# Another route for the turned row maxima of the last attention, and row sums' reciprocals on GpSimd

## The chip, the core and the metric

The kernel is one program on one core of a Trainium2 chip. The core has five engines with queues of their own: TensorE (PE in the profile, with its weight load PEld), VectorE (DVE), ScalarE (ACT), GpSimd (POOL) and SyncE (SP), which here only issues DMAs. They meet at semaphores. All times are microseconds of the device; less is better.

## The reference

A batch of 2 x 1024 tokens of width 256 goes through four layers: a state space layer with an MLP, a one-head attention with an MLP, a low-rank adapter, and last an attention with 16 heads of 16 columns. The change is in that last one alone:

```python
h = _sln(hidden, w, ln_g, ln_b, Wg, bg, Wb, bb)
qkv = (h @ Wqkv.T + bqkv).reshape(B, N, num_heads, hd, 3)
...
energy = jnp.einsum('bhqd,bhkd->bhqk', q, k)
att = jax.nn.softmax(energy, axis=-1) / D ** 0.5
out = jnp.einsum('bhqk,bhkd->bhqd', att, v)
...
out = out @ Wp.T + bp
h1 = out + hidden
h2 = _sln(h1, w, ln_g, ln_b, Wg, bg, Wb, bb)
return h2 + h1
```

The softmax needs the maximum of each row of energies (one query, all 1024 keys) before the exponentials, and the row's sum behind them. All is float32; Q and K are split into a high and a low part for the energies, three products of terms stacked in 48 rows.

## The kernel before, in words

**Units and steps.** The last attention is cut into 16 units: batch (2), group of four heads (4), half of the queries (2, 512 each). A unit has eight steps, one for each tile of 128 keys (`kt` 0 to 7), so there are 128 steps (`NSTEP`). Unit m has its steps 8m to 8m + 7.

**The two passes.** In a step (line 1571 on) TensorE makes four energies of 128 keys x 512 queries, one for each head (`energy`, L1555), into a ring of three PSUM banks of PA. ScalarE takes the exponential of each (L1122). `times_v` (L1566) multiplies the exponentials of the step before with V and adds into bank 3 of PA, 32 partitions for each head; one of its columns is a constant, and gives the row sums. The maxima are found ahead by a pass of their own: `maxpass` (L1526) makes energies with the queries on the partitions in a pair of PD's banks, and VectorE reduces them over the keys (L2097), already negated. Sixteen of these (`UNIT`) give a unit's 16 columns. 26 of the 256 are done ahead of step 0 (`LEAD`), then two in each step, until none is left behind step 114.

**The turn.** Once a unit's 16 reductions are done, VectorE joins their two halves (L2100) into `NMC`, 128 queries x 16. TensorE turns that with one transpose (`turn_max`, L1544) into 16 rows of 128 queries, in a bank pair of PD. VectorE rounds it to the high part (L2107) and subtracts for the low part (L2108), both 16x128, into `NMT`. SyncE then copies the rows by four DMAs (L721) under the stacked Q terms: with rows of ones under K the energy comes out with its maximum subtracted. The turn of unit m + 1 is in step `kt` = 4 of unit m, behind `times_v`; its rows are needed when unit m + 1 begins.

**The row sums.** In `kt` = 0 of unit m ScalarE copies the finished heads of unit m - 1 out of PSUM (L1108, into UO and TG by turns). GpSimd's `heads_out` then stores the four rows of sums in DRAM (L890), loads them back as 128x16 (L892), waits for VectorE's reciprocal of them (L2114, which stands in `kt` = 5 of VectorE's program), stores it (L894), loads it spread over 32 partitions for each head (L897, four DMAs), multiplies the heads with it (L901) and sends them to XT (L905, four DMAs). This runs for units 0 to 13; the last two are turned on TensorE.

**The reload.** Q and K terms of a head group lie in one of three places. When the units 2, 4, 6, 8 and 10 begin, a group is used up and SyncE loads another in its place (L690, four DMAs of 384 KB from `qk_terms`).

**What sets the order.** The list `SCHED` gives the stages in one order for all engines; each engine issues its own part in this order and waits at semaphores. Nothing is rearranged later.

Of the kernel before, what the change touches and what calls it, by code (L numbers as in the profile page):

```python
# [14 lines left out]
P = 128  # L15
# [11 lines left out]
GH = 4  # L27
# [100 lines left out]
def turn_step(m):  # L128

    return NT * m + (UNIT - LEAD) // 2 + 1  # L130
# [3 lines left out]
SOLO = turn_step(NUNIT - 1) + 1  # L134
for j in range(QJOBS):
    SCHED += [("qk3", QJOBS + j), ("mx", EARLY)]
    EARLY += 1
    if EARLY >= UNIT + 2 and ("tm", 0) not in SCHED:
# [42 lines left out]
def act_jobs(stage, b):  # L181

    if stage in ("n0", "m", "n1", "n2", "x2", "n3"):
        return turned(b, stage)
    if stage in ("ma", "mb"):
        return turned(b, "m")[:KB] if stage == "ma" else turned(b, "m")[KB:]
    if stage == "ad":
        return [(0, "ad", b)]
    if stage in ("gg", "ba", "gr", "gc", "gk", "lr"):
        return [(b, stage)]  # L190
    if stage in ("u0", "u1"):
        b, i = divmod(b, NTILE)
# [12 lines left out]
    if stage == "qk3":
        b, j = divmod(b, QJOBS)
        k, r = divmod(j, 2 * NC)
        side, c = divmod(r, NC)
        return [(b, "qk3", side, c, k)]
    if stage == "v3":  # L210
        b, j = divmod(b, TWO)
        return [(b, "v3", j)]
    if stage in ("a1", "a2"):
        return [(b, stage)]
    if stage == "f2":
        return [(b, "f2", j) for j in range(TWO)]
    return []
# [24 lines left out]
def max_jobs(stage, n):  # L242

    if stage == "mx":
        return [("max", n)]
    if stage == "step":
        turn = [("turn", TURN[n])] if n in TURN else []
        return turn + [("max", LEAD + 2 * n + i) for i in range(2) if LEAD + 2 * n + i < NMAX]
    return [("turn", n)] if stage == "tm" else []
# [22 lines left out]
def build(nc, I, out):  # L272
# [10 lines left out]
    with ctx:  # L283
# [15 lines left out]
        with ExitStack() as rounded:  # L299
# [13 lines left out]
            NMT = at("NMT", C20, [UNIT, NPART, P])  # L313
# [33 lines left out]
        MHALF = sb("MHALF", [P, NT])  # L347
        NM = sb("NM", [P, NT])
# [181 lines left out]
        s_nmc = sem("negmax_joined")  # L530
        s_nmrow = [sem(f"negmax_rows{m % 4}") for m in range(4)]
# [60 lines left out]
        def _(sp):  # L592
# [123 lines left out]
            for m in range(NUNIT):  # L716
                gg, c = divmod(m, NC)
                sp.wait_ge(s_mred, MJ[("turn", m)] + 1)
                for jj in range(JJ):
                    for s in range(NPART):  # L720
                        sp.dma_start(QS[KSTK + s:P:HROW, slot(gg), jj, c * HALF:(c + 1) * HALF].bitcast(F32),  # L721
                                     NMT[jj * NROW * TPC:(jj + 1) * NROW * TPC, s, :].bitcast(F32)
                                     ).then_inc(s_nmrow[m % 4], 16)
                if c == 0 and gg >= 1 and gg + 2 < B * NG:
                    stack(gg + 3)
# [10 lines left out]
        def _(po):  # L736
            po.memset(CTX[:, :, :], 0.0).then_inc(s_ctxz, 1)
            po.memset(ident[:, :], 0.0).then_inc(s_const, 1)
            po.memset(MHALF[:, :], -0.5).then_inc(s_const, 1)
            po.memset(HIDC[:, :, :], 0.0).then_inc(s_hidz, 1)  # L740
# [143 lines left out]

            def heads_out(m):
# [6 lines left out]
                po.dma_start(RS, SUMD.rearrange("j (a x) -> (j a) x", x=UNIT)).then_inc(s_sumin, 16)  # L892
                po.wait_ge(s_recip, m + 1)
# [8 lines left out]
                po.wait_ge(s_hn, m + 1)  # L902
                for j in range(GH):
# [4 lines left out]
            def step(n):  # L908
                m, kt = divmod(n, NT)
                if n == 0:  # L910
                    for b in range(B):
                        po.wait_ge(s_xn, (NORMED[("f2", b)] + 1) * NC)
                        for t in range(NT):
                            prebias(b, t, BC[:, BP3, :])
                if kt == 0 and 1 <= m < NUNIT - 1:
# [5 lines left out]
                 "f2": normed("f2", 1e-5), "qk3": qk3, "step": step, "end": normed("end", 1e-5)})  # L921
# [3 lines left out]
        def _(act):  # L925
# [177 lines left out]

            def copy_heads_out(m):
# [5 lines left out]
            def step(n):  # L1110
# [6 lines left out]
                for j in range(GH):  # L1117
                    if j == 3 and kt == 0 and m >= 1:
                        copy_heads_out(m - 1)
                    e = n * GH + j  # L1120
                    act.wait_ge(s_efull, e + 1)
                    act.activation(PB[:, n % 2, j, :], PA[:, e % NEB, :], ACT.Exp).then_inc(s_exp3, 1)  # L1122
                if n == NSTEP - 1:
# [8 lines left out]
                 "g": g, "qk3": qk3, "step": step})  # L1132
# [4 lines left out]
        def _(pe):  # L1137
# [403 lines left out]
            def turn_max(m):  # L1541
                pe.wait_ge(s_nmc, m + 1)
                o = pair_bank("turn", m)
                pe.transpose(PD[0:UNIT, o, 0:P], NMC[:, :], ident[:, :]).then_inc(s_mfull, 1)  # L1544

            def energy(step, j):
# [4 lines left out]
                e = step * GH + j  # L1551
                if e >= NEB:
                    pe.wait_ge(s_exp3, e - NEB + 1)
                rows = slice(h * HROW, h * HROW + KFULL)
# [15 lines left out]
            def step(n):  # L1570
# [27 lines left out]
                if n == SOLO - 1:  # L1598
                    hold["d"] = lambda: pe.wait_ge(s_mred, len(MJ))
# [39 lines left out]
            def p3(part):  # L1639
# [11 lines left out]
                 "n3": turn("n3", lambda b: XN[:, b], "f2"), "qk3": qk3, "v3": v3, "mx": maxpass, "tm": turn_max,  # L1651
# [5 lines left out]
        def _(ve):  # L1657
# [433 lines left out]
            def reduce_max(n):  # L2091
# [10 lines left out]
            def turned_max(m):  # L2102

                o = PD[0:UNIT, pair_bank("turn", m), 0:P]
                if m >= 1:
                    nmrow_in(ve, m - 1)
# [3 lines left out]
            def row_reciprocals(m):  # L2110
                ve.wait_ge(s_sumin, 16 * (m + 1))
                if m >= 1:
                    ve.wait_ge(s_recout, 16 * m)
                ve.reciprocal(RSR, RS).then_inc(s_recip, 1)  # L2114

            def step(n):
                m, kt = divmod(n, NT)
                for tag, x in max_jobs("step", n):
                    (turned_max if tag == "turn" else reduce_max)(x)
                if kt == 5 and 1 <= m < NUNIT - 1:  # L2120
                    row_reciprocals(m - 1)
# [40 lines left out]
            def end_sum(part):  # L2162
                b, h = divmod(part, NC)
                ve.wait_ge(s_rstd, NORM[("end", b)] * NC + h + 1)
                for t in range(h * TPC, (h + 1) * TPC):
# [12 lines left out]
                 "tm": turned_max, "step": step, "hd": heads_turned, "hx": heads_back, "p3": p3, "st": last_stats, "ea": end_scaled, "eb": end_sum})  # L2178
# [61 lines left out]
```

## Time and profile before

| what | us |
|---|---|
| median of 3 runs | 873.48 |
| lowest, highest | 872.41, 874.89 |
| span of the profiled execution | 872.2 |
| PE busy | 829.4 (95%) |
| DVE busy | 680.4 (78%) |
| ACT busy | 459.2 (53%) |
| POOL busy | 227.2 (26%) |

The profiled execution is told by its span alone; the median of the timed runs is 1.3 above it. The last attention's steps fill the stretch from about 505 to 855 us. The busy shares are means over all stages; for the change those of this stretch count. A busy PE is not PE at its peak, since its matmuls are pipelined and their ends are modelled.

### The profile page before, as it was taken

Reading aid. Unit: us, or ns where it says so; the run is one execution under the profiler, and the core shown is the slowest. Engines: PE = TensorE matmul, PEld = TensorE weight load, DVE = VectorE, ACT = ScalarE, POOL = GpSimd, SP = SyncE. Lnnn points to the kernel's source line nnn. Section 1 sums busy time; section 2 is a strip of 40 time slices with the busy share of each in tenths; the row PEclk is TensorE's granted clock in tenths of the full one; section 3 lists DMA queues with packets and bytes.
Section 4 is the critical chain, followed back from the end, with each engine's and each line's share of the span. In section 5 each row is a group of like instructions: output and inputs, shape, how many; then the busy total and the mean of one; then the engine's idle time right before and its main releaser. Section 6 shows DMA issues by size and latency. Waiting matters only on the chain.

```text
span 872.2 us, 13436 instructions
## 1 busy us (share of the span) xinstructions
PE 829.4 (95%) x5042; PEld 526.0 (60%) x5042; DVE 680.4 (78%) x1160; ACT 459.2 (53%) x840; POOL 227.2 (26%) x377
## 2 busy tenths in 40 slices
PE   5999999999999999999989989999999999999993
PEld 3667888988998998887835433343334333433342
DVE  7998667778558578647458979999999999999377
ACT  4746232143432443333232168878887888888760
POOL 4433512203003003112012620333333333333411
PEclk9999999999999999999989989999999999999998
DMA  8613132110000000000696600505050515000102
GB/s 310 260 50 98 49 99 99 49 53 1 1 1 1 2 1 1 1 1 1 183 212 152 255 1 3 94 21 93 21 94 21 93 22 99 23 25 21 27 25 73
DMA packets 29379, 57.40 MB, mean 66 GB/s; under 512 B 7228, under 2 KB 15152, under 8 KB 29314
## 3 DMA queue, kind: packets, MB, share of 16 engines
q1 hardware_dynamic: 22596, 44.40, 19.5%
q0 software_dynamic: 6720, 12.15, 4.8%
q8 instruction: 40, 0.66, 0.3%
q14 instruction: 23, 0.19, 0.1%
HBM read 39.26 MB, written 14.91 MB: 62 GB/s over the span
## 4 chain that ended last, share of the span: by engine, by line
PE 81%; DVE 11%; ACT 4%; issue 2%; DMA 1%; POOL 1%; SPq 0%; DVEq 0%; ACTq 0%
PE PA L1555 15%; PE PA L1566 14%; PE PD L1342 10%; PE PA L1320 8%; PE PD L1526 6%; PE PA L1431 5%; PE PD L1400 4%; PE PA L1268 3%; PE PA L1387 3%; PE PA L1261 2%; DVE NMX L2097 1%; PE PD L1624 1%; PE PA L1501 1%; PE PA L1421 1%; ACT R L1122 1%
## 5 line engine op out<-in xcount | busy, mean ns | idle before, releaser
L2097 DVE TENSOR_REDUCE NMX<-PD 128x2 f32<-128x1024 f32 x256 | 302.1, 1221 | 23.6 <-PE PD L1526 19.1
L1122 ACT ACTIVATE R<-PA 128x512 f32<-128x512 f32 x512 | 267.0, 603 | 70.2 <-PE PA L1555 68.5
L1555 PE MATMUL PA<-STKR 50*128 50x512 f32 x512 | 184.1, 450 | 3.8 <-ACT R L1122 2.7
L1555 PEld LDWEIGHTS PA<-STKR 50*128 50x128 f32 x512 | 82.3, 186 | 151.4 <-ACT R L1122 140.8
L1526 PE MATMUL PD<-STKR 48*128 48x512 f32 x512 | 148.4, 452 | 2.3 <-DVE NMX L2097 2.3
L1058 ACT ACTIVATE R<-PA,VEC 128x512 f32<-128x512 f32 x64 | 43.8, 687 | 104.1 <-PE PA L1320 91.6
L1342 PE MATMUL PD<-WHR,HSR 128*128 128x256 f32 x512 | 95.4, 286 | 0.5 <-DVE HSR L1942 0.5
L1342 PEld LDWEIGHTS PD<-WHR,HSR 128*128 128x128 f32 x512 | 82.1, 191 | 6.1 <-issue 2.0
L1320 PE MATMUL PA<-XSR,WHR 128*128 128x512 f32 x256 | 81.2, 398 | 3.8 <-issue 2.0
L1526 PEld LDWEIGHTS PD<-STKR 48*128 48x128 f32 x512 | 61.0, 186 | 28.1 <-DVE NMX L2097 13.8
L1941 DVE CAST HSR<-R 128x512 fp32r<-128x512 f32 x64 | 28.4, 444 | 57.8 <-ACT R L1058 57.8
L1342 PE MATMUL PD<-WLR,HSR 128*128 128x256 f32 x256 | 72.4, 283 | 0.0
L1566 PE MATMUL PA<-R 128*32 128x512 f32 x512 | 69.1, 612 | 0.0
L1566 PE MATMUL PA<-R,W 128*32 128x512 f32 x512 | 68.2, 605 | 0.0
L1320 PEld LDWEIGHTS PA<-XSR,WHR 128*128 128x128 f32 x256 | 45.2, 189 | 14.6 <-issue 7.5
L1942 DVE TENSOR_TENSOR HSR<-R,HSR 128x512 fp32r<-128x512 f32 x64 | 51.8, 809 | 2.2
L790 POOL TENSOR_TENSOR X<-X,BC 128x256 f32<-128x256 f32 x48 | 35.2, 754 | 60.4 <-DVE HSR L1942 48.7
L1320 PE MATMUL PA<-XSR,WLR 128*128 128x512 f32 x128 | 49.9, 390 | 0.0
L1342 PEld LDWEIGHTS PD<-WLR,HSR 128*128 128x128 f32 x256 | 48.9, 191 | 0.0
L1431 PE MATMUL PA<-VR,PTR 128*128 128x256 f32 x384 | 48.3, 284 | 0.0
L1431 PEld LDWEIGHTS PA<-VR,PTR 128*128 128x128 f32 x384 | 47.4, 192 | 0.6
L1070 ACT ACTIVATE R<-PD,NMS 128x1024 f32<-128x1024 f32 x16 | 17.8, 1115 | 54.1 <-DVE NMS L2014 53.9
(301 smaller groups left out, 1216.9 us busy)
## 6 DMA issues: line engine op xcount, KB each, us to landing
STKR<-qk_terms SPq DMA_DIRECT2D x32, 384.0 KB, 8.6
R<-in_l_w SPq DMA_DIRECT2D x8, 1024.0 KB, 5.1
W<-in_w SPq DMA_DIRECT2D x4, 1024.0 KB, 10.2
qk_terms<-PARTS SPq DMA_DIRECT2D x8, 512.0 KB, 3.7
qk_terms<-PARTS POOLq DMA_DIRECT2D x8, 512.0 KB, 3.4
S<-row_reciprocals POOLq DMA_DIRECT2D x56, 64.0 KB, 2.1
X<-in_x SPq DMA_DIRECT2D x4, 512.0 KB, 9.7
qk_terms<-PARTS SPq DMA_DIRECT2D x8, 256.0 KB, 4.6
```

The source lines that it names most:

```text
L790: i = po.tensor_tensor(x, x, row, ALU.add)
L1058: act.activation(dst, bank(b, tag, c, f_), func, bias=vec(bias, f_)).then_inc(s_aev, 1)
L1122: act.activation(PB[:, n % 2, j, :], PA[:, e % NEB, :], ACT.Exp).then_inc(s_exp3, 1)
L1320: m = pe.matmul(o, parts[w][:, k, f_ * P:(f_ + 1) * P], XS[:, c, x, k, :], start=(n == 0), stop=(n == len(terms) - 1))
L1342: m = pe.matmul(PD[:, (n + t) % 4, 0:D], HS[:, x, f_, t * P:(t + 1) * P], parts[w][:, f_, :], start=(f_ == 0 and (w, x) == TERMS[0]), stop ...
L1400: m = pe.matmul(PDF[:, t % 2, c * HALF:(c + 1) * HALF], QT[q][:, k, t * P:(t + 1) * P], KT[x][:, k, c * HALF:(c + 1) * HALF], start=(n == ...
L1431: m = pe.matmul(o[:, 0:D], PTR[:, x, t % NTURN, kt * P:(kt + 1) * P], V[v][:, kt, :], start=(n == 0), stop=(n == len(terms) - 1))
L1526: i = pe.matmul(PD[:, o + h, :], QS[rows, slot(gg), jj, q0:q0 + P], KS[rows, slot(gg), jj, kc * HALF:(kc + 1) * HALF], start=True, stop=True)
L1555: pe.matmul(PA[:, e % NEB, :], KS[rows, slot(gg), jj, kt * P:(kt + 1) * P], QS[rows, slot(gg), jj, c * HALF:(c + 1) * HALF], start=True, s ...
L1566: i = pe.matmul(PA[32 * j:32 * j + 32, 3, :], VP[b][:, kt, g_ * GH + j, :], PB[:, step % 2, j, :], start=(kt == 0), stop=(kt == NT - 1))
L1942: ve.tensor_tensor(lo, src, hi, ALU.subtract).then_inc(s_split, 1)
L2097: ve.tensor_reduce(out, PD[:, o:o + NROW, :], axis=AX_X, op=ALU.max, negate=True).then_inc(s_mred, 1)
```

## The change

The maxima are now split in two before the transpose, not behind it. Behind the join on VectorE, ScalarE copies `NMC` into the left half of a new tile `NMP`, which rounds it (`max_high`, in the step ahead of the turn, before its fourth exponential). GpSimd subtracts this from `NMC` for the right half (`max_low`). One transpose turns both halves, 128x32 into 32x128. It goes into the bank of PA that energy 0 of the same step had, ahead of `times_v`, so it waits for exponential 0, and energy 3, which uses that bank next, waits for its copy to `NMT`. This copy is one ScalarE operation (`max_turned`). The turn is one step later, in `kt` = 5. For unit 0 the three parts are stages of their own ("th", "tm"). VectorE's two operations on the turned maxima are gone.

GpSimd also takes the reciprocals: `heads_out` itself raises the sums to the power -1, with a tile of -1 as exponents, where it waited for VectorE. `max_low` of unit m + 2 stands in `heads_out(m)`, between the product with the reciprocals and the stores to XT; that of unit 1 stands in step 0, that of unit 0 among the stores of Q and K parts.

```diff
 def turn_step(m):
-    return NT * m + (UNIT - LEAD) // 2 + 1
+    return NT * m + (UNIT - LEAD) // 2 + 2
...
-            NMT = at("NMT", C20, [UNIT, NPART, P])
+            NMT = at("NMT", C20, [NPART * UNIT, P])
...
+        MONE = sb("MONE", [P, UNIT])
+        NMP = sb("NMP", [P, NPART * UNIT], F32R)
...
@@ sync
-                sp.wait_ge(s_mred, MJ[("turn", m)] + 1)
+                if m:
+                    sp.wait_ge(s_nmt, m)
+                else:
+                    evacuated(sp, 0, "tm")
...
@@ gpsimd
+            def max_low(m):
+                po.wait_ge(s_nmh, m + 1)
+                po.tensor_tensor(NMP[:, UNIT:].bitcast(F32), NMC[:, :], NMP[:, 0:UNIT].bitcast(F32), ALU.subtract
+                                 ).then_inc(s_nml, 1)
...
                 po.dma_start(RS, SUMD.rearrange("j (a x) -> (j a) x", x=UNIT)).then_inc(s_sumin, 16)
+                po.wait_ge(s_sumin, 16 * (m + 1))
+                po.tensor_tensor(RSR, RS, MONE[:, :], ALU.pow).then_inc(s_recip, 1)
                 po.wait_ge(s_recip, m + 1)
...
                 po.wait_ge(s_hn, m + 1)
+                if m + 2 < NUNIT:
+                    max_low(m + 2)
                 for j in range(GH):
...
@@ scalar
+            def max_high(m):
+                act.wait_ge(s_nmc, m + 1)
+                act.activation(NMP[:, 0:UNIT], NMC[:, :], ACT.Copy).then_inc(s_nmh, 1)
...
+            def max_turned(n):
+                m = TURN[n]
+                act.wait_ge(s_nmf, m)
+                nmrow_in(act, m - 1)
+                act.activation(NMT[:, :], PA[0:NPART * UNIT, (n * GH) % NEB, 0:P], ACT.Copy).then_inc(s_nmt, 1)
...
+                    if j == 3 and n in TURN:
+                        max_turned(n)
+                    if j == 3 and n + 1 in TURN:
+                        max_high(TURN[n + 1])
...
@@ tensor
-            def turn_max(m):
-                pe.wait_ge(s_nmc, m + 1)
-                o = pair_bank("turn", m)
-                pe.transpose(PD[0:UNIT, o, 0:P], NMC[:, :], ident[:, :]).then_inc(s_mfull, 1)
+            def turn_max(m, o):
+                pe.wait_ge(s_nml, m + 1)
+                return pe.transpose(o[0:NPART * UNIT, 0:P], NMP[:, :].bitcast(F32), ident[:, :])
...
+            def turn_in_step(n):
+                e = n * GH
+                pe.wait_ge(s_exp3, e + 1)
+                turn_max(TURN[n], PA[:, e % NEB, :]).then_inc(s_nmf, 1)
...
+                if j == 3 and step in TURN:
+                    pe.wait_ge(s_nmt, TURN[step])
...
                 energy(n, 2)
+                if n in TURN:
+                    turn_in_step(n)
                 if n >= 1:
                     times_v(n - 1)
-                if n in TURN:
-                    turn_max(TURN[n])
                 energy(n, 3)
...
@@ vector
+                    if m:
+                        ve.wait_ge(s_nml, m)
                     ve.tensor_tensor(NMC[:, :], NMX[:, m % 2, 0, :], NMX[:, m % 2, 1, :], ALU.min).then_inc(s_nmc, 1)
...
-                link(ve.tensor_copy(NMT[:, 0, :], o))
-                ve.tensor_tensor(NMT[:, 1, :], o, NMT[:, 0, :], ALU.subtract).then_inc(s_mred, 1)
...
-                ve.wait_ge(s_sumin, 16 * (m + 1))
-                if m >= 1:
-                    ve.wait_ge(s_recout, 16 * m)
-                ve.reciprocal(RSR, RS).then_inc(s_recip, 1)
```

The order of TensorE around the turn of unit 1, before the change, in the step `kt` = 4 of unit 0. PD<-STKR is a pass for the maxima, PA<-STKR an energy, PA<-R a part of `times_v`, and `probs3_ready` counts the exponentials:

```order
L1555 MATMUL PA<-STKR 128x512 [waits probs3_ready]
L1566 MATMUL PA<-R 32x512 [waits probs3_ready]
L1566 MATMUL PA<-R 32x512 x3
L1544 MATMUL PD<-ident,NMC 16x128 [waits maxpass_reduced,negmax_joined]
L1555 MATMUL PA<-STKR 128x512 [waits probs3_ready]
```

And of the change, in `kt` = 5 of unit 0:

```order
L1607 MATMUL PA<-STKR 128x512 [waits probs3_ready]
L1585 MATMUL PA<-ident,NMP 32x128 [waits negmax_low_ready,probs3_ready]
L1618 MATMUL PA<-R 32x512 [waits probs3_ready]
L1618 MATMUL PA<-R 32x512 x3
L1607 MATMUL PA<-STKR 128x512 [waits probs3_ready,negmax_turned_copied]
```

The transpose moved from behind `times_v` to ahead of it and a step later, and its wait is now for GpSimd's low part (`negmax_low_ready`) in place of VectorE's join.

The order of GpSimd in `heads_out` of unit 0, before the change. UO holds the copied heads, C the sums and their reciprocals, S the spread reciprocals and the product:

```order
L890 DMA row_sums<-UO 4x512 [waits heads_out_copied]
L892 DMA C<-row_sums 128x16 [waits row_sums_stored]
L894 DMA row_reciprocals<-C 128x16 [waits reciprocals_ready]
L897 DMA S<-row_reciprocals 32x512 [waits reciprocals_stored]
L897 DMA S<-row_reciprocals 32x512 x3
L901 TENSOR_TENSOR S<-UO,S 128x512 [waits reciprocals_spread]
L905 DMA XT<-S 16x512 [waits heads_out_normed]
```

And of the change, for the same unit:

```order
L907 DMA row_sums<-UO 4x512 [waits heads_out_copied]
L909 DMA C<-row_sums 128x16 [waits row_sums_stored]
L911 TENSOR_TENSOR C<-C,MONE 128x16 [waits row_sums_spread]
L913 DMA row_reciprocals<-C 128x16 [waits reciprocals_ready]
L916 DMA S<-row_reciprocals 32x512 [waits reciprocals_stored]
L916 DMA S<-row_reciprocals 32x512 x3
L920 TENSOR_TENSOR S<-UO,S 128x512 [waits reciprocals_spread]
L899 TENSOR_TENSOR NMP<-NMC,NMP 128x16 [waits negmax_high_ready,heads_out_normed]
L926 DMA XT<-S 16x512 x4
```

Two operations came in: the power (L911) behind the load of the sums, and the low part of unit 2's maxima (L899) behind the product.

## Rows read from the trace of the kernel before

**Rows 1.** The page's part 1 of the kernel before: busy us (share), instructions

```profile
PE 829.4 (95%) x5042; PEld 526.0 (60%) x5042; DVE 680.4 (78%) x1160; ACT 459.2 (53%) x840; POOL 227.2 (26%) x377
```

**Rows 2.** Chain of waits, 600 to 625: start us, us, engine, tile, line

```profile
603.97 0.21 PE PD L1544
...
608.38 0.99 PE PA L1566 x8
...
610.99 0.99 PE PA L1566 x8
...
614.66 0.60 ACT UO L1108
...
615.80 0.50 PE PA L1555
```

**Rows 3.** Timeline of all engines, 600 to 632: start, us, engine, line, operation [idle before]

```profile
604.33 0.27 DVE L2107 CAST NMT<-PD 16x128 fp32r<-16x128 f32 x1
...
609.84 2.07 ACT L1122 ACTIVATE R<-PA 128x512 f32<-128x512 f32 x4 [0.54 <-PE PA L1555]
...
612.68 2.36 DVE L2097 TENSOR_REDUCE NMX<-PD 128x2 f32<-128x1024 f32 x2 [0.25 <-PE PD L1526]
```

**Rows 4.** Timeline of ScalarE: copies of the heads of units 0 and 1

```profile
530.05 0.60 ACT L1108 ACTIVATE UO<-PA 128x512 f32<-128x512 f32 x1
...
551.19 0.60 ACT L1108 ACTIVATE TG<-PA 128x512 f32<-128x512 f32 x1
```

**Rows 5.** Timeline of GpSimd: the row sums' round trips

```profile
530.94 0.61 POOL L890 DMA_DIRECT2D row_sums<-UO  x1 [23.93 <-ACT UO L1108]
532.94 0.59 POOL L892 DMA_DIRECT2D C<-row_sums  x1 [1.39 <-DMA row_sums<-UO]
...
564.57 0.57 POOL L892 DMA_DIRECT2D C<-row_sums  x1 [7.79 <-DMA row_sums<-TG]
...
610.41 0.55 POOL L894 DMA_DIRECT2D row_reciprocals<-C  x1 [2.53 <-DVE C L2114]
...
617.88 1.97 POOL L905 DMA_DIRECT2D XT<-S  x4 [0.29 <-POOL S L901]
```

**Rows 6.** DMA issues, 560 to 760: count, KB each, median us to landing

```profile
C<-row_sums POOLq DMA_DIRECT2D x10, 8.0 KB, 1.9
...
row_sums<-UO POOLq DMA_DIRECT2D x5, 8.0 KB, 1.7
row_sums<-TG POOLq DMA_DIRECT2D x4, 8.0 KB, 8.1
```

**Rows 7.** GpSimd by line and form: the powers, busy us, mean ns

```profile
L785 POOL TENSOR_TENSOR RST<-VE,MHALF 128x4 f32<-128x4 f32 x16 | 17.5, 1095 | 1.3
...
L833 POOL TENSOR_TENSOR ADS<-ADS,MHALF 2x1 f32<-2x1 f32 x1 | 0.6, 568 | 0.1
```

**Rows 8.** DMA issues from 551.1 to 553.1

```profile
STKR<-qk_terms SPq DMA_DIRECT2D x4, 384.0 KB, 8.1
```

**Rows 9.** DMA from 553.9 to 556.1: the one queue that moved packets, the issues

```profile
q1 hardware_dynamic: 96, 0.33, 105.4%
...
XT<-S POOLq DMA_DIRECT2D x4, 32.0 KB, 8.7
```

**Rows 10.** Windows: length, busy of PE, PEld, DVE, ACT, POOL, then PEclk, DMA

```profile
511.00:512.00 1.00, 1.00 (x8) 0.74 (x6) 0.00 (x0) 0.00 (x1) 0.00 (x0) 0.51 0.00 0
```

**Rows 11.** Timeline of PE, 506 to 515: restart, and times_v of two steps

```profile
507.10 0.79 PE L1555 MATMUL PA<-STKR 50*128 50x512 f32 x1 [1.77 <-ACT R L1122]
...
509.30 1.93 PE L1566 MATMUL PA<-R 128*32 128x512 f32 x8
...
513.07 1.06 PE L1566 MATMUL PA<-R 128*32 128x512 f32 x8
```

**Rows 12.** Timeline around the first transpose, 485 to 530: PE, then GpSimd

```profile
490.80 0.27 PE L1544 MATMUL PD<-ident,NMC 128*16 128x128 f32 x1 [0.72 <-DVE NMX L2097]
...
491.60 0.71 POOL L569 DMA_DIRECT2D qk_terms<-PARTS  x1 [1.63 <-DVE PARTS L2070]
```

More of the change, by code:

```diff
@@ L137 @@
     EARLY += 1
-    if EARLY >= UNIT + 2 and ("tm", 0) not in SCHED:
+    if EARLY == UNIT + 1:
+        SCHED.append(("th", 0))
+    if EARLY >= UNIT + 3 and ("tm", 0) not in SCHED:
         SCHED.append(("tm", 0))
@@ L246, in max_jobs @@
     if stage == "step":
-        turn = [("turn", TURN[n])] if n in TURN else []
-        return turn + [("max", LEAD + 2 * n + i) for i in range(2) if LEAD + 2 * n + i < NMAX]
-    return [("turn", n)] if stage == "tm" else []
+        return [("max", LEAD + 2 * n + i) for i in range(2) if LEAD + 2 * n + i < NMAX]
+    return []
 def number(jobs_of):
@@ L530, in build @@
         s_nmc = sem("negmax_joined")
+        s_nmh = sem("negmax_high_ready")
+        s_nml = sem("negmax_low_ready")
+        s_nmf = sem("negmax_turned_full")
+        s_nmt = sem("negmax_turned_copied")
         s_nmrow = [sem(f"negmax_rows{m % 4}") for m in range(4)]
@@ L920, in _ @@
                  "pr": normed("pr", 1e-6, rms=True), "d1": prebias_in_mlp(1, lambda b: BC[:, MB2, :]), "x2": x2,
-                 "f2": normed("f2", 1e-5), "qk3": qk3, "step": step, "end": normed("end", 1e-5)})
+                 "f2": normed("f2", 1e-5), "qk3": qk3, "tm": max_low, "step": step, "end": normed("end", 1e-5)})
         @block.scalar
@@ L1131, in _ @@
                  "qk": qk, "att": att("att"), "az": att("az"), "x2": copied("x2", lambda b: X2T[b]), "a1": rank_rows("a1", 0), "a2": rank_rows("a2", 1),
-                 "g": g, "qk3": qk3, "step": step})
+                 "g": g, "qk3": qk3, "th": max_high, "tm": first_max_turned, "step": step})
             assert all(by_dve for by_dve, _ in AE[seen[0]:])
@@ L1551, in energy @@
                 e = step * GH + j
+                rows = slice(h * HROW, h * HROW + KFULL)
+                if j == 3 and step in TURN:
+                    pe.wait_ge(s_nmt, TURN[step])
                 if e >= NEB:
                     pe.wait_ge(s_exp3, e - NEB + 1)
-                rows = slice(h * HROW, h * HROW + KFULL)
                 pe.matmul(PA[:, e % NEB, :], KS[rows, slot(gg), jj, kt * P:(kt + 1) * P],
@@ L2099, in reduce_max @@
                     ve.wait_ge(s_mred, MJ[("max", n)] + 1)
+                    if m:
+                        ve.wait_ge(s_nml, m)
                     ve.tensor_tensor(NMC[:, :], NMX[:, m % 2, 0, :], NMX[:, m % 2, 1, :], ALU.min).then_inc(s_nmc, 1)
-            def turned_max(m):
-                o = PD[0:UNIT, pair_bank("turn", m), 0:P]
-                if m >= 1:
-                    nmrow_in(ve, m - 1)
-                link(ve.tensor_copy(NMT[:, 0, :], o))
-                ve.tensor_tensor(NMT[:, 1, :], o, NMT[:, 0, :], ALU.subtract).then_inc(s_mred, 1)
-            def row_reciprocals(m):
-                ve.wait_ge(s_sumin, 16 * (m + 1))
-                if m >= 1:
-                    ve.wait_ge(s_recout, 16 * m)
-                ve.reciprocal(RSR, RS).then_inc(s_recip, 1)
-            def step(n):
[L2117 to L2121, printed above, removed]
+            def step(n):
+                for _, x in max_jobs("step", n):
+                    reduce_max(x)
             def heads_turned(m):
@@ L2177, in _ @@
                  "f2": f2, "fn": lambda b: normalise("f2", b, True), "qk3": qk3, "v3": v3, "mx": reduce_max,
-                 "tm": turned_max, "step": step, "hd": heads_turned, "hx": heads_back, "p3": p3, "st": last_stats, "ea": end_scaled, "eb": end_sum})
+                 "step": step, "hd": heads_turned, "hx": heads_back, "p3": p3, "st": last_stats, "ea": end_scaled, "eb": end_sum})
             assert sd[0] == len(DJ)
```

19 lines of the change are left out of this document (13 added, 6 removed).

## The prediction

> **What bounds the kernel now.** I read the page's busy shares first, then the chain of waits, then the timeline of one unit. The page shows a PE that is busy for 95% of the span [rows 1]. That is no proof that PE has no room, so the chain comes next. In the last attention it stays almost wholly on PE: one step is a repeat of 2.61 us (610.99 - 608.38), with 0.99 us of times_v in it [rows 2]. The timeline says why. ScalarE does four exponentials in 2.07 us and then idles 0.54 us until an energy is there, VectorE idles 0.25 us a step before its two reductions [rows 3]. So neither is the bound; the bound is a loop: energy 3, its exponential, energy 2 of the next step, times_v, energy 3. Whatever makes PE wait between energy 2 and times_v is paid in full, and what VectorE gives up is worth nothing as long as it has its 0.25 us. Before the change a unit of eight steps takes 21.14 us (551.19 - 530.05) [rows 4]: 8 x 2.605 is 20.84, the transpose adds its 0.21 us [rows 2], the copy of the heads about 0.1.
>
> **What VectorE gives up: 0.** Per unit two small operations on the turned maxima and one reciprocal. Their cover is the idle time before the reductions. What comes instead on ScalarE (two small copies a unit) falls into its 0.54 us of idle time. The VectorE copy of 16x128 took 0.27 us [rows 3]; at 0.3 for each of the two, 15 x 0.6 = 9 us is the price without that cover. I take 0.
>
> **The transpose itself: +1.5 us.** Before, it stood behind times_v and cost 0.21 us. Now it needs the first exponential of its own step (its bank). An exponential takes 2.07/4 = 0.52 us, times_v starts 0.5 us behind energy 2, so it slips to 0.52 + 0.21, about 0.25 to 0.3 us late. Net +0.1, 15 times.
>
> **The wait that is added: the large term.** The transpose now waits for the low parts, a GpSimd subtraction. For units 2 to 15 this stands inside heads_out, behind the whole round trip of the row sums of the unit just finished, ahead of which GpSimd does nothing else. So 14 turns hang on that chain, which starts at the copy of the heads (kt = 0) and must be over by kt = 5 of the same unit. Times from the start of that copy:
> The sums' store starts 0.89 later (530.94 - 530.05), the load 2.00 after it [rows 4, 5]. The load lands in 1.9 us [rows 6]; with 0.2 to see it, 2.1. Then the power, P. Then 0.3 to the store of the reciprocals, and 7.47 from there to the stores of the heads (617.88 - 610.41: issue and landing of the reciprocals, then the product) [rows 5]. Here stands the subtraction, 0.3 (an estimate from the 0.27 us of so small an operation in [rows 3]; between 0.2 and 0.5), and 0.1 for PE to see it. Sum 13.2 + P.
> P is not in the trace for 16 columns. The nearest are 1095 ns for 128x4 and 568 ns for 2x1, both powers [rows 7]. By the slope, 176 ns a column, 16 columns cost 568 + 15 x 176 = 3.2 us. The ends are 1.1 (no growth) and 4.4 (four times the 128x4). I take 3.2, since the two rows do differ. The chain then takes 16.4 us.
> PE is at its transpose at 1.14 (energy 2 of kt = 1, at 615.80, less the copy's start, 614.66 [rows 2]) + 4 x 2.61 + 0.52 = 12.1 us. It waits **4.3 us** (2.2 to 5.5). Behind it on PE's queue stand times_v, energy 3, and all maximum passes; ScalarE waits for energy 3, VectorE for the passes. No engine can make it up, because the next unit's chain again starts at its own kt = 0. Even with P = 0 the chain is late by 1.1 us.
>
> **The five units with a reload.** In units 2, 4, 6, 8 and 10 SyncE issues four loads of 384 KB at the very moment of the copy [rows 8]. Before, GpSimd issued its four XT transfers and then the store of the sums into that burst. XT took 8.7 us to land, in a stretch in which every packet was of the hardware queue and none of GpSimd's [rows 9]; the store took 8.1, where without a burst (from UO) it takes 1.7 [rows 6]; the load behind it could start only at 564.57, 13.38 after the copy [rows 5]. Now the store is issued at 0.9 us. Either it is caught, or the load behind it is, since that would be issued at 2.9 us, later than the SyncE loads. If the store is caught, it has no XT ahead, for which I take 0.9 us off: the load starts at 12.5 and the chain ends at 12.5 + (13.2 - 2.9) + 3.2 = 26.0. PE waits **13.9 us**. If only the load is caught, about 2 us less. This is five times.
>
> By the Trainium skill (DMA: Bandwidth & Descriptors, Queues, rings and completion order) each engine alternates between the queue rows that have work, packet by packet. By that rule the small transfers would hardly be held, and these units would wait 4.3 us like the others. The trace of this kernel speaks against it [rows 9], but it shows XT (SBUF to SBUF) and not a store of 8 KB issued at the start of the burst, so a rival carries it.
>
> **The clock.** PE began again at 507.10 after 1.77 us of idle time [rows 11], and up to 512 the granted clock was 0.51 [rows 10], the 1.2 GHz level; the times_v of 513.07 is back to 1.06 us from 1.93. A step at the low level took 3.77 us (513.07 - 509.30 [rows 11]) instead of 2.61, and the low level lasted 4.9 us from the restart. 4.9/3.77 x 1.16 = 1.5 us for each stall, if stalls of 4 us and more do the same. 14 x 1.5 = 21 us (0 to 2.5 each).
>
> The Trainium skill (TensorE: Matmul & The Clock Gate, The HAM clock gate) has the engine fall to its lower level when it is idle, and return after sustained work. The trace agrees.
>
> **The first unit: +2.6 us.** Its transpose stood at 490.80 on PE. Now the subtraction stands on GpSimd behind the seventh pair of stores of Q and K parts, whose first issue starts at 491.60 and takes 0.71 [rows 12]; with the second at 0.6 and the subtraction the low part is ready at about 493.3, 2.5 to 2.6 us late, on a PE that the chain goes through there. From 0 to 4.
>
> **Sum.** 9 x 4.3 = 38.7; 5 x 13.9 = 69.5; clock 21; transposes 1.5; first unit 2.6: 133.3 us. The profiled execution spans 872.2 us, 1.3 below the median of 873.48. 872.2 + 133.3 + 1.3 = **1006.8 us**, said as 1006.
>
> **Rivals.**
> A. The small transfers are not held by the reload. For it: the store is issued at the start of the burst, before its packets are in full flow. Against: the load behind it is not, and nothing of GpSimd's moved then. Then 14 x 4.3 + 21 + 4.1 = 85.3: **959 us**. This is also what the skill's rule would give.
> B. The power doesn't grow with its columns: P = 1.1. Each of 14 waits is 2.1 shorter, 29 us: **978 us**. For it: only that the two rows also differ in partitions (2 and 128).
> C. The clock holds through the stalls: **986 us**. Against: it fell after less.
> D. Not slower. The place is the same transpose: if the round trip of the sums fits into 12.1 us, PE never waits, the copies ride in idle time, and the transpose, hidden behind the exponential's wait, costs nothing: 873.5 - 15 x 0.21 = **870 us**. It needs the trip without the power to shrink from 13.2 to below 9 us. Nothing in the profile would make it so: store, load, store and spread are dependent, and each has its 1.7 to 2 us of landing.
>
> **Chances.** The forecast with its own spread (stalls of 3.5 to 5 and 11 to 15 us) 60%, about 985 to 1025 by itself; A 16%, B 12%, C 5%, D 3%, a longer power or slower transfers (over 1035) 4%. The range that holds 8 in 10 reaches from 948 (A with a somewhat cheaper power) to 1035 (P = 4.4 adds 17 us, a longer low clock up to 14). A change under 0.3%, 2.6 us, could not be told from none. Faster by more: D alone, 3%. Within: 2%, for stalls that just vanish. Slower: 95%.
>
> **What would show it.** In the profile after: 15 transposes of a 32x128 result on PE, one in kt = 5 of each unit, 14 with idle time ahead put down to a GpSimd subtraction; a unit of some 27 us where there is no reload and some 37 where there is; a power of about 3.2 us; the sums' store or load landing only when the SyncE loads have; a granted clock below 1 behind each stall; VectorE's share down by the stretch alone. I am wrong if the idle time ahead of the transposes is under 1 us, and wrong in size if the units with a reload stall like the rest, or if the power is near 1 us.

## The result, and the profile after

The median went from 873.37 us (4 runs, 872.41 to 874.89) to **1003.16 us** (4 runs, 1002.32 to 1008.23). The ratio is 1.150, with a 95% interval from 1.148 to 1.152: the kernel is 15% slower, 129.8 us.

The profiled execution of the changed kernel took 1008.23 us, the longest of the four; its span is 1006.3 us, 134.1 above the 872.2 of before. The decomposition below is of this one execution; the other three spans were 1000.3, 1001.5 and 1001.1 us, so some 5 of the 134 us are particular to it.

From the page of the changed kernel: part 1 (busy us, share, instructions), the clock row of part 2, part 4 (what the last-ending chain consists of), and of part 5 the line of the transpose (count, busy, mean ns, idle time before it and its releaser).

```profile
PE 871.3 (87%) x5042; PEld 542.8 (54%) x5042; DVE 670.4 (67%) x1114; ACT 464.1 (46%) x872; POOL 272.1 (27%) x408
...
PEclk9999999999999999999898877789677887877797
...
PE 59%; DMA 15%; POOL 9%; DVE 8%; ACT 4%; issue 4%; SPq 0%; DVEq 0%; POOLq 0%; ACTq 0%
...
L1585 PE MATMUL PA<-ident,NMP 128*32 128x128 f32 x16 | 5.8, 360 | 92.9 <-POOL NMP L899 92.9
```

PE's busy time *rose* by 42 us beside [rows 1] although it does the same number of matmuls: the same work at a lower clock, as the row of PEclk shows for the last half. The chain of the kernel before had 1% each in DMAs and on GpSimd:

```profile
PE 81%; DVE 11%; ACT 4%; issue 2%; DMA 1%; POOL 1%; SPq 0%; DVEq 0%; ACTq 0%
```

Now it runs for a quarter through them. And PE idles 92.9 us ahead of sixteen transposes, always for GpSimd's low part: 3.2 of it in the first, none in the second.

The waits of the changed kernel from 510 to 960 (engine, operation and line, what ended the wait: total us, times, longest):

```profile
DVE NMX L2149 <- PE PD L1568: 154.8, 95, 13.8
...
PE PA L1585 <- POOL NMP L899: 89.7, 14, 11.8
ACT NMT L1140 <- PE PA L1585: 82.4, 14, 11.3
...
POOL C L909 <- DMA row_sums<-TG: 48.5, 7, 9.2
```

Of these four the second is the cause. The first and the third are its followers, VectorE and ScalarE standing still because PE does. The last one is why five of the fourteen waits are longer than the rest.

ScalarE's copies of the heads mark the units. The first ones after the change, to lay beside [rows 4]:

```profile
532.31 0.60 ACT L1146 ACTIVATE UO<-PA 128x512 f32<-128x512 f32 x1
560.76 0.60 ACT L1146 ACTIVATE TG<-PA 128x512 f32<-128x512 f32 x1
596.07 0.60 ACT L1146 ACTIVATE UO<-PA 128x512 f32<-128x512 f32 x1
```

Unit 1 takes 28.45 us and unit 2, with a reload, 35.31, where each took 21.15. Over units 1 to 14 the sum is:

| | excess | wait at the transpose | transpose | left for the clock |
|---|---|---|---|---|
| 9 units without reload | 60.1 | 33.0 (3.37 to 4.20 each) | 0.5 | 26.6 |
| 5 units with reload | 70.2 | 56.6 (10.92 to 11.79 each) | 0.3 | 13.3 |
| up to the first copy of heads | 2.3 | | | |
| behind the last | 1.5 | | | |

Together 134.1 us. The 0.06 us a unit for the transpose is from the runs in which it doesn't wait (below). The clock's part is a remainder here: 2.8 us on average, but between 1.2 and 4.2 in single units, and not larger behind the long waits. One experiment measures it by itself.

**The round trip that PE waits for.** GpSimd in unit 1 of the changed kernel (start, us, engine, line, operation, [idle before <- what ended it]):

```profile
533.20 0.61 POOL L907 DMA_DIRECT2D row_sums<-UO  x1 [5.80 <-ACT UO L1146]
535.21 0.59 POOL L909 DMA_DIRECT2D C<-row_sums  x1 [1.39 <-DMA row_sums<-UO]
537.17 2.92 POOL L911 TENSOR_TENSOR C<-C,MONE 128x16 f32<-128x16 f32 x1 [1.38 <-DMA C<-row_sums]
540.40 0.59 POOL L913 DMA_DIRECT2D row_reciprocals<-C  x1 [0.30 <-POOL C L911]
542.42 1.99 POOL L916 DMA_DIRECT2D S<-row_reciprocals  x4 [1.42 <-DMA row_reciprocals<-C]
546.19 1.26 POOL L920 TENSOR_TENSOR S<-UO,S 128x512 f32<-128x512 f32 x1 [1.78 <-DMA S<-row_reciprocals]
547.52 0.22 POOL L899 TENSOR_TENSOR NMP<-NMC,NMP 128x16 f32<-128x16 f32 x1
```

From the copy (532.31) to the end of the subtraction are 15.4 us, of which the subtraction itself is 0.22. And in unit 2, whose copy is at 560.76, at the moment of a reload:

```profile
561.65 0.57 POOL L907 DMA_DIRECT2D row_sums<-TG  x1 [11.97 <-ACT TG L1146]
571.33 0.58 POOL L909 DMA_DIRECT2D C<-row_sums  x1 [9.12 <-DMA row_sums<-TG]
573.49 2.92 POOL L911 TENSOR_TENSOR C<-C,MONE 128x16 f32<-128x16 f32 x1 [1.58 <-DMA C<-row_sums]
...
583.83 0.22 POOL L899 TENSOR_TENSOR NMP<-NMC,NMP 128x16 f32<-128x16 f32 x1
```

Only one piece differs by more than 0.2 us: GpSimd waits 9.12 us for the landing of a store of 8 KB, where it waits 1.39 in unit 1.

**PE around the transpose of unit 1.** Its timeline, then the windows of the same stretch (window: length, busy us of PE, PEld, DVE, ACT and POOL, then PEclk, DMA share, GB/s):

```profile
547.88 0.37 PE L1585 MATMUL PA<-ident,NMP 128*32 128x128 f32 x1 [3.52 <-POOL NMP L899]
548.19 1.94 PE L1618 MATMUL PA<-R 128*32 128x512 f32 x8
...
552.25 1.93 PE L1618 MATMUL PA<-R 128*32 128x512 f32 x8
...
556.32 1.77 PE L1618 MATMUL PA<-R 128*32 128x512 f32 x8
...
559.63 1.06 PE L1618 MATMUL PA<-R 128*32 128x512 f32 x8
```

```profile
546.00:548.00 2.00, 0.12 (x1) 0.10 (x1) 0.00 (x0) 0.00 (x0) 1.73 (x3) 0.89 0.00 0
548.00:556.00 8.00, 8.00 (x33) 3.29 (x32) 2.99 (x3) 3.42 (x8) 1.67 (x4) 0.50 0.09 21
556.00:558.00 2.00, 2.00 (x10) 0.20 (x8) 1.73 (x2) 1.04 (x3) 0.00 (x0) 0.55 0.00 0
558.00:562.00 4.00, 3.92 (x28) 1.79 (x24) 2.97 (x3) 3.31 (x7) 0.35 (x1) 1.00 0.10 14
```

PE stood still for 3.52 us. Then it worked without a pause and yet had the 1.2 GHz level (granted clock 0.50) for nearly 10 us: `times_v` 1.94, 1.93, 1.77 us, and 1.06 again in the fourth step. The two full steps at the low level take 4.06 and 4.07 us instead of 2.61, and a part of the third does too. So in this unit the wait of 3.5 us is paid a second time: unit 1 lost 28.45 - 21.15 - 3.52 - 0.06 = 3.7 us to the clock.

### The profile page after: what moved, and what is told of

The parts are those of the page before. It is cut to its first block, busy times and chain, and to the rows that moved or that the text cites. A ratio compares the mean times of both kernels' runs of the same rounds, so it can differ in the third digit from the quotient of the medians.

```text
span 1006.3 us, 13484 instructions
## 1 busy us (share of the span) xinstructions
PE 871.3 (87%) x5042; PEld 542.8 (54%) x5042; DVE 670.4 (67%) x1114; ACT 464.1 (46%) x872; POOL 272.1 (27%) x408
## 4 chain that ended last, share of the span: by engine, by line
PE 59%; DMA 15%; POOL 9%; DVE 8%; ACT 4%; issue 4%; SPq 0%; DVEq 0%; POOLq 0%; ACTq 0%
PE PA L1618 10%; PE PD L1384 9%; PE PA L1362 7%; PE PA L1607 7%; DMA row_sums<-TG 5%; PE PA L1473 4%; POOL C L911 4%; PE PD L1568 4%; PE PD L1442 3%; DMA S<-row_reciprocals 3%; DMA C<-row_sums 3%; DMA row_reciprocals<-C 2%; PE PA L1310 2%; PE PA L1429 2%; POOL S L916 2%
## 5 line engine op out<-in xcount | busy, mean ns | idle before, releaser
L1607 PE MATMUL PA<-STKR 50*128 50x512 f32 x512 | 203.2, 497 | 3.6 <-ACT R L1164 2.7
L1607 PEld LDWEIGHTS PA<-STKR 50*128 50x128 f32 x512 | 93.9, 208 | 185.5 <-ACT R L1164 131.2
L1568 PE MATMUL PD<-STKR 48*128 48x512 f32 x512 | 171.6, 488 | 3.9 <-DVE NMX L2149 3.9
L1568 PEld LDWEIGHTS PD<-STKR 48*128 48x128 f32 x512 | 79.0, 210 | 25.1 <-DVE NMX L2149 11.4
L1585 PE MATMUL PA<-ident,NMP 128*32 128x128 f32 x16 | 5.8, 360 | 92.9 <-POOL NMP L899 92.9
L1618 PE MATMUL PA<-R 128*32 128x512 f32 x512 | 83.4, 730 | 0.0
L1618 PE MATMUL PA<-R,W 128*32 128x512 f32 x512 | 78.5, 689 | 0.0
## 6 DMA issues: line engine op xcount, KB each, us to landing
qk_terms<-PARTS SPq DMA_DIRECT2D x8, 512.0 KB, 3.7
qk_terms<-PARTS POOLq DMA_DIRECT2D x8, 512.0 KB, 3.5
X<-in_x SPq DMA_DIRECT2D x4, 512.0 KB, 9.3
```

The costliest lines, as they stand in the source:

```text
L1568: i = pe.matmul(PD[:, o + h, :], QS[rows, slot(gg), jj, q0:q0 + P], KS[rows, slot(gg), jj, kc * HALF:(kc + 1) * HALF], start=True, stop=True)
L1607: pe.matmul(PA[:, e % NEB, :], KS[rows, slot(gg), jj, kt * P:(kt + 1) * P], QS[rows, slot(gg), jj, c * HALF:(c + 1) * HALF], start=True, s ...
L1618: i = pe.matmul(PA[32 * j:32 * j + 32, 3, :], VP[b][:, kt, g_ * GH + j, :], PB[:, step % 2, j, :], start=(kt == 0), stop=(kt == NT - 1))
```

## The experiments

All but one start from the changed kernel. The theory is that of the prediction: PE waits for the low part, since this stands behind the whole round trip of the sums; the power and the reload make that trip longer, and the clock falls in the wait.

**1. Only the order of the low part.** First the low part on VectorE, one step ahead of the turn (and those of units 0 and 1 there too):

```diff
 def step(n):                      # VectorE
+    if n + 1 in TURN:
+        ve.wait_ge(s_nmh, m + 1)
+        ve.tensor_tensor(NMP[:, UNIT:], NMC, NMP[:, 0:UNIT], ALU.subtract).then_inc(s_nml, 1)
...
 def heads_out(m):                 # GpSimd
-    if m + 2 < NUNIT:
-        max_low(m + 2)
```

> The low part is subtracted by VectorE, ahead of its two reductions in kt = 4; all else as in the changed kernel (transpose ahead of times_v, ScalarE's two copies, reciprocals on GpSimd). Theory (the whole loss is the turn's wait for the low part behind heads_out, with the clock that falls in that wait): the loss of 130 us goes, 875 us (872 to 879), no idle time over 1 us ahead of the transposes, units of 21.2 to 21.4 us, clock 1.00. Rival (the transpose ahead of times_v, or ScalarE's copies ahead of the fourth exponential, cost by themselves): 15 x 1 us or more stay, 888 us or more.

Then on GpSimd still, but between the store of the sums and the load behind it:

```diff
 def heads_out(m):
     po.dma_start(SUMD, uo[HD:P:32, :]).then_inc(s_sumout, 16)
+    if m + 2 < NUNIT:
+        max_low(m + 2)
...
     po.wait_ge(s_hn, m + 1)
-    if m + 2 < NUNIT:
-        max_low(m + 2)
```

> The low part stays on GpSimd, but its call moves inside heads_out from behind the product to right behind the store of the sums, so the subtraction waits only for ScalarE's high part of kt = 4 and the round trip of the sums runs behind it. Theory (it is where the subtraction stands in GpSimd's order, not GpSimd's speed): 875 us (872 to 880) as on VectorE, the round trip ending some 10 us later in each unit with nobody waiting for it. Rival (GpSimd is too slow for the job whatever the order, or the later round trip delays the copy of the heads or the projection at the end): over 885 us, with a wait for the heads or for the reload's burst.

Measured: 878.25 us (875.95 to 879.21) for the first, ratio to the kernel before 1.005 (1.0033 to 1.0068), and 876.4 us (874.21 to 883.06) for the second, 1.0038 (1.0018 to 1.0058). Of the 130 us, 4.4 and 2.6 are left (before: 873.82); both times lie in the ranges expected, at less than 2% from before. The profile of the second kernel is of its longest run (span 881.2); it shows where the wait went. GpSimd in unit 1:

```profile
539.42 0.61 POOL L907 DMA_DIRECT2D row_sums<-UO  x1 [5.90 <-ACT UO L1146]
549.08 0.21 POOL L899 TENSOR_TENSOR NMP<-NMC,NMP 128x16 f32<-128x16 f32 x1 [9.04 <-ACT NMP L1130]
549.28 0.60 POOL L911 DMA_DIRECT2D C<-row_sums  x1
551.18 2.92 POOL L913 TENSOR_TENSOR C<-C,MONE 128x16 f32<-128x16 f32 x1 [1.30 <-DMA C<-row_sums]
```

GpSimd now waits 9.04 us for ScalarE's high part, 87.7 us in all, and behind the first transpose PE waits for no low part any more. In both runs a unit is 21.20 to 21.21 us on average (before: 21.15), so the later and wider transpose, both copies on ScalarE and the power cost 0.06 us a unit together. What is left besides sits at the first transpose, where PE still waited 2.60 us (VectorE) and 3.20 us (GpSimd): the first expectation, no idle time over 1 us, didn't hold there (experiment 6).

**2. The power.** Alone in the kernel before, with VectorE's reciprocals taken out and nothing else changed:

```diff
 def heads_out(m):
     po.dma_start(RS, ...).then_inc(s_sumin, 16)
+    po.wait_ge(s_sumin, 16 * (m + 1))
+    po.tensor_tensor(RSR, RS, MONE[:, :], ALU.pow).then_inc(s_recip, 1)
     po.wait_ge(s_recip, m + 1)
```

> The kernel before with only the reciprocals moved to GpSimd (the power behind the load of the sums), the maxima as before. Theory (in the kernel before nobody waits for the round trip, and the reciprocal on VectorE was in idle time): 873.4 us, within 0.3%, the round trip ending some 5 us earlier in each unit. Rival (VectorE's wait for the sums held its reductions): faster by 3 us or more. Rival two (GpSimd's power makes the heads late for the projection): slower by 3 us or more.

Measured: 872.02 us (870.87 to 876.6, 12 runs) against 872.63, ratio 0.9998 (0.9984 to 1.0013). A power of 2.92 us is free where only XT waits for it. The round trip ended even earlier than expected: the first XT store of unit 1 is 15.4 us behind the copy of heads, and was 24.2 (554.22 - 530.05).

In the changed kernel it was replaced by a product (the output then lacks the division by the sums):

```diff
-po.tensor_tensor(RSR, RS, MONE[:, :], ALU.pow).then_inc(s_recip, 1)
+po.tensor_tensor(RSR, RS, MONE[:, :], ALU.mult).then_inc(s_recip, 1)
```

> The changed kernel with the power replaced by a product of the same size on GpSimd, so the heads of units 0 to 13 are multiplied with the negated sums and not divided: a part of the computation is left out. It makes each of 14 waits 2.7 us shorter (power 2.92 us, product about 0.25). Theory one (the clock falls only when PE's wait is long, and each fall costs about 3 us): waits of 3.5 us become 0.8 and the clock holds there, so 9 units win about 6 us and 5 win 2.7, 67 us in all: 936 us. Theory two (the clock's cost does not hang on the wait's length, or is small): 14 x 2.7 = 38 us less, 965 us.

Measured: 953.07 us (950.95 to 955.19, 2 runs), ratio 1.091 (1.0873 to 1.0945). That is 50 us less than the whole change, and between the two numbers expected. The product takes 0.22 us, so each wait is 2.7 us shorter, 14 x 2.7 = 38; the waits fell from 89.7 to 52.7 us, as that says. The other 12 us are clock, again as a remainder: here not all of the short stalls cost any. The transposes of units 1 and 3:

```profile
542.72 0.27 PE L1585 MATMUL PA<-ident,NMP 128*32 128x128 f32 x1 [0.78 <-POOL NMP L899]
...
597.92 0.37 PE L1585 MATMUL PA<-ident,NMP 128*32 128x128 f32 x1 [1.08 <-POOL NMP L899]
```

Behind the wait of 0.78 us the granted clock stayed at 1.00 (544 to 552) and the unit took 21.95 us. Behind that of 1.08 it was 0.79 from 596 to 604, and the unit took 23.57. So neither "only the long stalls lower the clock" nor "all of them do" holds: near 1 us it goes either way (behind 1.22 us in unit 7 it stayed at 1.00). And the dearest stretch of this run stands behind its shortest wait, 0.61 us in unit 14, where the unit took 32.40 us for 22.75 before:

```profile
896.00:904.00 8.00, 8.00 (x27) 2.66 (x19) 0.69 (x1) 2.44 (x6) 0.00 (x0) 0.50 0.00 1
```

The granted clock was 0.50 from 889 to 908 us, with PE busy all the time from the transpose (889.34) on: 9.0 us for the clock in one unit. What kept it down wasn't tried.

**3. The reload.** The same transfers, a sixteenth of their columns (the Q and K terms of the later groups are then incomplete):

```diff
-sp.dma_start(STK[rows, slot(gg), side], DR[b, k, side, ...]).then_inc(s_stack[gg], 16)
+nt = T if gg < NSLOT else T // 16
+sp.dma_start(STK[rows, slot(gg), side, :, 0:nt], DR[b, k, side, ..., 0:nt]).then_inc(s_stack[gg], 16)
```

> The changed kernel with the five late reloads cut to a sixteenth of their columns (same number of DMAs, 24 KB each instead of 384; the groups from the fourth on keep old terms in the rest, so a part of the data is left out). Theory (the reload's burst holds GpSimd's store of the sums): the store lands in about 2 us in every unit, the five waits fall from 11.4 to 3.5 us, 5 x 7.8 = 39 us less: 964 us. Rival (the store is slow for another reason, as TG's place): nothing changes, 1003 us.

Measured: 969.91 us (968.57 to 971.25, 2 runs), ratio 1.110 (1.1073 to 1.1131): 33 us less than the change by the medians, 39.6 by the spans of the profiled executions, where 39 were expected. Unit 2 of this run on GpSimd:

```profile
560.47 0.57 POOL L908 DMA_DIRECT2D row_sums<-TG  x1 [11.20 <-ACT TG L1147]
562.73 0.58 POOL L910 DMA_DIRECT2D C<-row_sums  x1 [1.69 <-DMA row_sums<-TG]
```

GpSimd's wait for the store is back from 9.12 to 1.69 us, and all fourteen waits of PE are between 3.3 and 4.0 us. It was the volume on SyncE's queue that held the store of 8 KB. In the changed kernel, from 562.6 to 568 us, only that queue moved packets, and the first of GpSimd's queue (q0) come behind 568:

```profile
q1 hardware_dynamic: 266, 0.96, 105.6%
```

Why GpSimd's packets came last wasn't tried.

The Trainium skill (DMA: Bandwidth & Descriptors, Queues, rings and completion order) has the engines alternate packet by packet between queue rows that have work. By that the store would hardly have been held; the runs show that it was, in all five reloads, and the measurement decides.

**4. The clock.** Matmuls that nobody reads, in the wait: first with the shape of an energy, 13 in a unit without reload and 46 in one with.

```diff
     pe.wait_ge(s_exp3, e + 1)
+    for _ in range(46 if unit in (2, 4, 6, 8, 10) else 13 if unit else 0):
+        pe.matmul(PA[:, e % NEB, :], KS[0:50, ..., 0:128], QS[0:50, ..., 512 columns], start=True, stop=True)
     turn_max(TURN[n], PA[:, e % NEB, :]).then_inc(s_nmf, 1)
```

> The changed kernel with matmuls that nobody reads ahead of the transpose, into the bank that the transpose then overwrites: 13 of 512 columns (about 2.8 us) in units without a reload, 46 (about 9.9 us) in units 2, 4, 6, 8, 10. They fill most of the wait and should end before the low part is there. Theory (about 40 of the 130 us are the low clock behind each wait): the granted clock stays at 1.00, units without a reload take about 25 us instead of 28, with one about 32.5 instead of 35.3, together some 38 us less: 965 us. Rival (the time behind the wait is a refill of the pipeline and not the clock): no gain, 1003 us or more.

Measured: 1024.95 us (1024.62 to 1025.29, 2 runs), ratio 1.175 (1.1727 to 1.1777). A miss by 60 us. In units 1 and 3 it did what was expected: 24.70 and 24.58 us, 3.7 and 3.6 less than without, the clock at 1.00. In units 5, 7 and 11, filled with 13 as well, it did not: 28.26, 28.86 and 28.26 us. In unit 2 it did this (windows as above):

```profile
570.00:574.00 4.00, 4.00 (x16) 3.22 (x16) 0.26 (x1) 0.00 (x0) 3.07 (x2) 0.85 0.00 1
574.00:578.00 4.00, 4.00 (x11) 3.00 (x11) 0.00 (x0) 0.00 (x0) 2.00 (x4) 0.50 0.24 67
578.00:590.00 12.00, 12.00 (x39) 7.12 (x41) 1.23 (x2) 1.93 (x5) 3.43 (x6) 0.50 0.06 12
```

PE was busy for 100% of the time, with the matmuls of 50 rows alone, and the clock fell to 0.50 all the same. The fill took 16.59 us (568.80 to 585.4), most of it at the low level, longer than the wait it should have filled. In unit 5, whose 13 matmuls began at 673.31 with no idle time around them, it fell too:

```profile
676.00:677.00 1.00, 1.00 (x3) 0.75 (x3) 0.00 (x0) 0.00 (x0) 0.92 (x3) 0.50 0.00 0
```

So this run can't say what the clock costs; it shows that a busy PE isn't enough to keep it (last section).

The fill that worked is 3 or 11 float32 matmuls of 128 rows, each of two instructions:

```diff
-        pe.matmul(PA[:, e % NEB, :], KS[0:50, ..., 0:128], QS[0:50, ..., 512 columns], start=True, stop=True)
+        pe.matmul(PA[:, e % NEB, :], ident[:, :], BC[:, 0:2, :].rearrange("p s d -> p (s d)"), start=True, stop=True)
```

> The changed kernel with idle-time matmuls of the kind that the MLPs use, 128 rows and 512 columns in float32 (0.9 us each), 3 ahead of the transpose in units without a reload and 11 in units 2, 4, 6, 8, 10; nobody reads them. In the run with matmuls of 50 rows the clock held behind 13 of them and fell within 46 of them. Theory (each wait costs its own length and then about 3.5 us of low clock): the clock holds in all units, 24.8 us for a unit without a reload and 32 with one, 14 x 3 = 42 us less than the changed kernel's 1003, 961 us. Rival (the time behind a long wait isn't the clock): units with a reload stay at 35 us, 978 us.

Measured: 970.4 us (968.35 to 972.44, 2 runs), ratio 1.111 (1.1069 to 1.1149). Its unit 2, PE and then the clock:

```profile
567.19 9.71 PE L1597 MATMUL PA<-BC,ident 128*128 128x512 f32 x22
578.31 0.28 PE L1585 MATMUL PA<-ident,NMP 128*32 128x128 f32 x1 [1.41 <-POOL NMP L899]
578.52 1.06 PE L1623 MATMUL PA<-R 128*32 128x512 f32 x8
```

```profile
570.00:580.00 10.00, 8.59 (x30) 3.41 (x30) 0.00 (x0) 0.27 (x1) 6.30 (x12) 1.00 0.12 33
580.00:590.00 10.00, 9.92 (x64) 3.63 (x60) 8.95 (x8) 8.71 (x17) 0.76 (x2) 1.00 0.04 10
```

The low part comes no sooner, PE is just as late, and `times_v` behind it takes 1.06 us instead of 1.94. Units without reload are 24.6 to 25.8 us (unit 14 26.41, for 22.75 before) and those with one 32.4 to 32.6 (35.0 in one, where PE idled 2.77 us behind the fill and the clock fell after all). Most are 21.2 plus a wait of 3.5 or 11.3, with nothing left over. The span is 966.4 us, 39.9 under that of the change's profiled execution, 2.0 of it up to the first copy of heads: 38 us for the clock in fourteen units, where the table's remainder was 39.9. By the medians the clock's part is smaller, 33 us, in line with the shorter spans of the other executions of the change, and the 961 us expected were missed by 9. The rival, that the time behind a long wait isn't the clock, wanted units with a reload to stay at 35 us, and fails.

**5. Is a version with both low parts early better than before?** The second kernel of experiment 1, and unit 0's low part ahead of the seventh pair of stores on GpSimd:

```diff
 def qk3(j):
+    if j == QJOBS + 6:
+        max_low(0)
     if j >= QJOBS:
         evacuated(po, *qk3_job(j))
...
-"tm": max_low
```

> The kernel with the low part behind the store of the sums, and unit 0's low part on GpSimd ahead of the seventh pair of stores instead of behind it. Theory (the 2 to 5 us that the run with the low part behind the store still had over the kernel before are unit 0's turn: 3.2 us of wait, and a low clock behind it in some executions): 873.5 us, within 0.3% of before, idle time ahead of the first transpose under 1 us. Rival (they are the transposes' new place, 0.06 us a unit, and something at the end): 876 us as there.

Measured: 874.41 us (870.88 to 875.54, 12 runs) against 873.12, ratio 1.0005 (0.999 to 1.002). The first transpose is on time:

```profile
489.03 0.27 PE L1587 MATMUL PA<-ident,NMP 128*32 128x128 f32 x1 [0.28 <-POOL NMP L901]
```

So the whole change, splitting, copies, wider transpose and power, gains nothing once the two subtractions stand right. What it still costs, 0.06 us a unit, is too small for the medians. No version tried beats the kernel before.

**6. The first unit.** It is read from all the runs, and experiment 5 takes it away. From VectorE's join to the first table load of ScalarE's exponentials it is 17.94 us before. With the low part on VectorE it is 19.85, and with it behind the seventh pair of stores 22.96 (low parts moved behind the sums' store), 23.0 (the change) or 20.41 (product instead of power); in experiment 5 it is 17.49. In the change:

```profile
489.29 0.71 POOL L576 DMA_DIRECT2D qk_terms<-PARTS  x1 [1.65 <-DVE PARTS L2122]
489.99 0.56 POOL L577 DMA_DIRECT2D qk_terms<-PARTS  x1
490.57 0.23 POOL L899 TENSOR_TENSOR NMP<-NMC,NMP 128x16 f32<-128x16 f32 x1
```

PE waits 3.19 us at this transpose, and the granted clock from 490 to 500 was 0.68. In the run with 20.41 the clock held (1.00 in the same window): the wait alone is worth 2.5 us, the clock behind it, in those executions where it falls, as much again. In experiment 1's second profile it fell (0.66), and 8.5 of the 9.0 us that its span has over the 872.2 of before lie ahead of the first copy of heads.

## Why the prediction was right

The time predicted was 1006 us, measured 1003.16. The mechanism was right at every step: the place of the wait, its releaser, the fourteen turns, the longer stall in five of them, the clock. Two sizes were off in opposite directions, the waits 18.5 us too long and the clock 19 too short (in the profiled execution). That they cancel, and that the sum came within 3 us, is luck.

- **What VectorE gives up, 0:** right. The two kernels of experiment 1 and the last one take VectorE's work away, with units of 21.20 us.
- **The transpose, +0.1 each:** 0.06 in the runs without a wait.
- **The wait, 4.3 each:** 3.37 to 4.20 in nine units, mean 3.7. PE came to its transpose at 544.36 (547.88 less 3.52), 12.05 us behind the copy (12.1 predicted). The chain took 15.6 instead of 16.4: 0.3 of that is the power (2.92 for 3.2), 0.35 the stretch from the store of the reciprocals to the subtraction (7.12 for 7.47).
- **The power, 3.2:** 2.92 us. The slope from two rows of other shapes [rows 7] came within 10%. Rival B fails here.
- **The reload, 13.9 each:** 10.9 to 11.8. That the store is caught, and not only the load, was right, and rival A falls with it. The size was too long by 2.6 us: the load starts 10.57 us behind the copy, not 12.5, a time that was carried over from a store issued behind XT, and the 0.8 from above comes on top. It is the largest error in the waits, 13 of their 18.5 us.
- **The clock, 1.5 each, 21 us:** this step failed in size. It measured 2.8 us each in the profiled execution, 38 to 40 in all, beyond the top of its own bounds (2.5); by the medians it is 33, or 2.4 each, just inside them. The prediction took the length of the low level (4.9 us) from one restart [rows 10, 11] after a wait of 1.77 us, and stretched it over all stalls "if stalls of 4 us and more do the same". They don't: in unit 1 it lasted nearly 10 us from the restart. Part of that is where the clock fell. Before, it fell at about 505.4, 1.7 us ahead of the restart and behind a first stall of 1.33 us; in unit 1 of the change it fell only at about 547.6, when the wait was nearly over. A low step also costs 4.06 us, not the 3.77 of that row, which was at the low level only up to 512.0. Rival C, a clock that holds, fails with the same rows.
- **The first unit, +2.6:** the wait was 3.19 and is worth 2.5, as argued. In the profiled execution the lowered clock made it 5.1 from VectorE's join to the table load. At the first copy of heads only 2.3 show, because there the join itself came 2.3 us earlier than before (484.89 for 487.22).
- **Rival D** needed a trip without the power below 9 us. It is 12.5 (15.4 less 2.92).

The sum by terms, predicted against measured: waits 108.2 and 89.7, clock 21 and 40, transposes 1.5 and 0.8, ends of the stage 2.6 and 3.8.

## What to carry to other kernels

A small operation moved to an engine that seems idle takes over everything ahead of it in that engine's program, here 15.4 us of DMA round trips for a subtraction of 0.22 us; before moving it, lay that engine's timeline beside the moment at which the result is needed. A stall of TensorE has to be priced with the slow stretch behind it, which here came to 2.8 us on average (1.2 to 4.2), beside waits of 3.7 and 11.3. And in a profile it is the releaser of the wait that shows the fault (GpSimd, busy for 27%), not the busy share of any engine.

## What the runs showed of the hardware

- A clock lowered with PE 100% busy: in a row of 46 matmuls of 50 rows the granted clock went to 0.50 some 4 us after they began; in a row of 13 it held in units 1 and 3 and fell in units 5 and 11; 22 instructions of 128 rows held it at 1.00. The same 50-row energies run at 1.00 over whole units when they are mixed with `times_v` and the passes. Which property decides (rows, type, what stands between them, what came before) was not separated.
- How long the low level lasts doesn't follow the length of the stall. From the restart it was 4.9 us behind 1.77 us (before), 5.2 behind the 3.19 of the first transpose, nearly 10 behind 3.5 us, nearly 8 behind 11.4 (restart at 584.20, a granted clock of 0.52 until 592 and 1.00 from there), and 19 behind 0.61 (product instead of power, unit 14). Why was not tried.
- A store of 8 KB by GpSimd takes 1.7 us to land, and 9.4 when SyncE is issuing four loads of 384 KB at that moment; with loads of 24 KB it takes 1.9.
- GpSimd's power on 128x16 takes 2.92 us, 13 times the subtraction or the product of that shape (0.22).
